# A 232-column form for the last two-tile block of an expert, in a graph-attention and mixture-of-experts kernel

## The diff under test

A last block of two tiles whose second tile holds at most 104 rows (232 in both) becomes kind 3. For it TensorE runs a block with 232 columns in place of 256: the up-projections move 232 columns, and the down-projection of the second tile loads 104 columns of weights in place of 128 and still moves 256. The other engines treat kind 3 as kind 1 and work on 256 columns. TensorE's outer loop now turns once for each expert of three tiles or of kind 3, its body holds a fourth block form, its count of digits has three more register operations in a block, and the loop (124 KB of instructions) is placed at the head of a fetch line. VectorE computes the kinds with three more operations.

```diff
+    FEW = 2 * P - 24
...
         def final_kind(eng, regs):
-            return eng.snap(regs[1], min_val=0, max_val=2)
+            return eng.snap(regs[1], min_val=0, max_val=3)
...
-                with dve.If(kind != 1):
+                with dve.If((kind & 1) != 1):
...
                 link(dve.tensor_scalar(kind[:, :], rest[:, :], P / 2, 2.0, ALU.is_le, ALU.mult))
-                link(dve.tensor_scalar(kind[:, :], kind[:, :], -1.0, None, ALU.add))
+                link(dve.tensor_scalar(rest[:, :], rest[:, :], float(FEW - P), 2.0, ALU.is_le, ALU.mult))
+                link(dve.tensor_scalar(rest[:, :], rest[:, :], 1.0, None, ALU.add))
+                link(dve.tensor_tensor(kind[:, :], kind[:, :], rest[:, :], ALU.subtract))
                 link(dve.tensor_tensor(kind[:, :], kind[:, :], odd[:, :], ALU.mult))
-                link(dve.tensor_scalar(kind[:, :], kind[:, :], 1.0, None, ALU.add))
+                link(dve.tensor_tensor(kind[:, :], kind[:, :], rest[:, :], ALU.add))
+                link(dve.tensor_scalar(odd[:, :], kind[:, :], 1.0, None, ALU.not_equal))
...
             pe.reg_alu(even, kind, 1, ALU.bitwise_and)
+            pe.reg_alu(part, kind, 1, ALU.logical_shift_right)
+            pe.reg_alu(part, part, 1, ALU.bitwise_xor)
+            pe.reg_alu(even, even, part, ALU.bitwise_and)
...
             with pe.If(odd_ones > 0):
-                with pe.Fori(0, odd_ones):
+                with nc.Fori(0, odd_ones, engines=[pe.engine], head_slot={pe.engine: 0}):
                     twos()
                     with pe.If_eq(kind, 2):
                         routed(WIDE, count_odd, NARROW)
                     with pe.Else():
-                        routed(WIDE, count_odd)
+                        with pe.If_eq(kind, 3):
+                            routed(2, count_odd, FEW)
+                        with pe.Else():
+                            routed(WIDE, count_odd)
```

More of the change, by code:

```diff
@@ L525, in expert @@
                     add_tile(q)
-                with pool.If(final_kind(pool, regs) != 1):
+                with pool.If((final_kind(pool, regs) & 1) != 1):
                     add_tile(2)
@@ L748, in expert @@
                     pass
-                with act.If(kind != 1):
+                with act.If((kind & 1) != 1):
                     routed(WIDE, e, nxt, fresh, None)
@@ L1495, in next_digit @@
                 elif step == 4 * (REGS - 1) + 3:
+                    pe.reg_alu(part, kind, 1, ALU.logical_shift_right)
+                elif step == 4 * (REGS - 1) + 4:
+                    pe.reg_alu(part, part, 1, ALU.bitwise_xor)
+                elif step == 4 * (REGS - 1) + 5:
+                    pe.reg_alu(even, even, part, ALU.bitwise_and)
+                elif step == 4 * (REGS - 1) + 6:
                     pe.reg_alu(part, digits[0], 2, ALU.logical_shift_right)
-                elif step == 4 * (REGS - 1) + 4:
+                elif step == 4 * (REGS - 1) + 7:
                     pe.reg_alu(part, part, (1 << (DIGIT - 2)) - 1, ALU.bitwise_and)
-                elif step == 4 * (REGS - 1) + 5:
+                elif step == 4 * (REGS - 1) + 8:
                     pe.reg_add(part, part, even)
-                elif step == 4 * (REGS - 1) + 6:
+                elif step == 4 * (REGS - 1) + 9:
                     pe.reg_mul(part, part, ends)
-                elif step == 4 * (REGS - 1) + 7:
+                elif step == 4 * (REGS - 1) + 10:
                     pe.reg_add(twos_to, twos_to, part)
-                elif step == 4 * (REGS - 1) + 8:
+                elif step == 4 * (REGS - 1) + 11:
                     pe.reg_sub(twos_left, twos_to, twos_done)
```

## The program it belongs to

```python
def _swiglu(x, w1, w2, w3):
    a = x @ w1
    return a * jax.nn.sigmoid(a) * (x @ w2) @ w3

gate_out = x @ gate_w + routing_bias
top_v, top_i = jax.lax.top_k(gate_out, K)                       # K = 4, E = 16
chosen = jax.nn.one_hot(top_i, E, dtype=x.dtype).sum(axis=-2)
masked = jnp.where(chosen > 0, gate_out, NEG)
weights = jax.nn.softmax(masked, axis=-1) * chosen
out = _swiglu(x, sw1, sw2, sw3)
for e in range(E):
    out = out + _swiglu(x, w1[e], w2[e], w3[e]) * weights[..., e:e + 1]
```

## Where the time went without the edit

| | |
|---|---|
| median of 3 runs | 923.3 us (923.23 to 925.56) |
| the profiled execution's own time | 925.39 us |
| its span | 923.5 us |
| TensorE matmul busy | 888.4 us (96%) |
| VectorE busy | 605.9 us (66%) |
| ScalarE busy | 492.5 us (53%) |
| GpSimd busy | 164.4 us (18%) |
| share of TensorE in the chain of waits | 86% |
| granted TensorE clock, mean | 0.994 of full speed |
| instruction queues of the DMA | 35 packets, 0.45 MB |

### One profiled run, no edit

How to read it: one execution, slowest core, us unless ns; L and a number is a source line. 1 busy time by engine, 2 the same in 40 slices (tenths; PEclk the granted TensorE clock), 3 DMA queues, 4 the chain that set the end, 5 groups by cost and what they waited for, 6 DMA issues and landing times.

```text
span 923.5 us, 20549 instructions
## 1 busy us (share of the span) xinstructions
PE 888.4 (96%) x6350; PEld 858.7 (93%) x6350; DVE 605.9 (66%) x1278; ACT 492.5 (53%) x968; POOL 164.4 (18%) x144
## 2 busy tenths in 40 slices
PE   6999997999989989999999999999999999999998
PEld 5888886999989989999999999999999999999997
DVE  5576769773555564468646875665778677767774
ACT  2565224333445544467545775555667666656573
POOL 2100031047700120102110111111020112102020
PEclk9999999999999999999999999999999999999999
DMA  9990322323452352137514774351477667646422
GB/s 349 317 255 1 103 70 80 129 78 110 121 169 68 86 140 49 28 96 197 147 30 118 205 194 127 85 158 36 133 203 201 158 178 198 180 128 159 125 68 78
DMA packets 65087, 123.69 MB, mean 134 GB/s; under 512 B 7330, under 2 KB 36852, under 8 KB 65020
## 3 DMA queue, kind: packets, MB, share of 16 engines
q1 hardware_dynamic: 44588, 99.52, 36.0%
q0 software_dynamic: 10064, 12.89, 7.8%
q10 hardware_dynamic: 10400, 10.83, 4.1%
HBM read 97.79 MB, written 26.60 MB: 135 GB/s over the span
## 4 chain that ended last, share of the span: by engine, by line
PE 86%; DVE 6%; issue 3%; DVEq 2%; DMA 0%; ACT 0%; SPq 0%; ACTq 0%
PE bank L1312 48%; PE bank L1323 16%; PE bank L1331 8%; PE bank L1238 6%; PE bank L1286 5%; PE bank L1267 2%; DVE xTl L902 1%; PE bank L1204 1%; DVEq L354 1%; DVE w_low L908 1%; DVE hid L1077 1%; DMA cv<-in_attn_cols 0%; DVE ysb L1120 0%; ACT hh L656 0%; PE bank L1209 0%
## 5 line engine op out<-in xcount | busy, mean ns | idle before, releaser
L1312 PE MATMUL bank<-xTh,w_high 128*128 128x256 f32 (+5 forms) x1144 | 257.4, 306 | 17.0 <-DVE hid L1077 8.4
L1312 PE MATMUL bank<-xTl,w_high 128*128 128x256 f32 (+5 forms) x1144 | 249.6, 300 | 0.5 <-DVE xTl L902 0.5
L1312 PE MATMUL bank<-xTh,w_low 128*128 128x256 f32 (+5 forms) x1144 | 249.9, 300 | 0.0
L656 ACT ACTIVATE hh<-hid 128x256 fp32r<-128x256 f32 (+3 forms) x286 | 130.6, 457 | 178.7 <-PE bank L1331 123.9
L1067 DVE TENSOR_TENSOR hl<-hid,hh 128x256 fp32r<-128x256 f32 (+3 forms) x286 | 136.0, 476 | 132.7 <-ACT hh L656 127.8
L1077 DVE TENSOR_TENSOR hid<-hid,bank 128x256 f32<-128x256 f32 (+3 forms) x286 | 134.8, 471 | 110.6 <-PE bank L1312 106.5
L1312 PEld LDWEIGHTS bank<-xTh,w_high 128*128 128x128 f32 (+1 forms) x1144 | 179.9, 187 | 23.6 <-DVE hid L1077 10.9
L511 POOL DMA_INDIRECT token_sums<-ysb,dest x51 | 91.1, 1786 | 557.4 <-DVE ysb L1120 417.4
L1312 PEld LDWEIGHTS bank<-xTl,w_high 128*128 128x128 f32 (+1 forms) x1144 | 184.2, 186 | 1.4 <-DVE xTl L902 0.9
L1312 PEld LDWEIGHTS bank<-xTh,w_low 128*128 128x128 f32 (+1 forms) x1144 | 184.8, 187 | 0.5
L908 DVE TENSOR_TENSOR w_low<-stage,w_high 128x768 fp32r<-128x768 f32 (+1 forms) x190 | 182.4, 960 | 0.1
(11 more groups left out here) (165 smaller groups left out, 578.0 us busy)
## 6 DMA issues: line engine op xcount, KB each, us to landing
stage<-in_w_ffn SPq DMA_DIRECT2D x180, 384.0 KB, 3.2
expert_inputs<-fill SPq DMA_DIRECT2D x19, 546.0 KB, 12.1
xg<-expert_inputs ACTq DMA_DIRECT2D x23, 409.5 KB
adj_sb<-in_adjT SPq DMA_DIRECT2D x1, 7744.0 KB, 24.0
stage<-in_w_ffn SPq DMA_DIRECT2D x18, 304.0 KB, 3.7
token_sums<-ysb ACTq DMA_DIRECT2D x3, 384.0 KB, 2.9
out<-token_sums SPq DMA_DIRECT2D x1, 1152.0 KB
xres<-in_x SPq DMA_DIRECT2D x2, 512.0 KB, 5.0
```

Source lines behind the costliest of these rows:

```text
L656: act.activation(hh[0:r, c % 2, 0:n], hid[0:r, c % 2, 0:n], ACT.Copy).then_inc(hh_ready, 1)
L1312: last = pe.matmul(ps[bank[c % 2]][0:r, 0:n], w[:, o:o + r], x[:, k, 0:n], start=(s == 0), stop=(s == len(terms) - 1))
```

## Expected

The prediction took the tensor engine, busy for 96% of the span, to bound the routed stage. It summed 923.3 - 8 (fewer columns) + 2 (code entries, longer loop) = 917.3 us, range 911 to 940.

## Measured

Change in run time: +19.6%.

The changed kernel took 1106.4 us (median of 4 runs, 1104.74 to 1108.05) against 924.4 us before (median of 4 runs); the ratio is 1.196 (95% interval 1.194 to 1.198). It is 182 us slower.

The account below looks back on a forecast made before the run.

Parts of the forecast that it names:

- one first entry: TensorE's loop: first entries into more code and the loop's growth cost 2 us, for one 4.2 us issue gap at most.
- 2 us for the longer loop: TensorE's outer loop: the term added against the gain for first entries into more code and the loop's growth, 2 us.
- milder counter-case: TensorE's loop: longer, it misses code at each of 14 turns by 2 us or more, ending near 945 us.
- The price of a column: Twelve up-matmuls: 0.0053 us a column, so 0.13 us less at 232 columns than at 256.
- 8 experts took the form and not 7: Routed two-tile last blocks: an estimated 7 of 9 experts have at least 24 empty rows and take the new form.
- nine of the eleven chunks: Up-projections of a block: nine of eleven gain, as TensorE sometimes waits for VectorE's first product; 1.15 us a block.
- the 8 us forecast: Up-projections at 232 columns in the routed stage: 1.15 us saved a block, times 7, 8 us.
- The strongest counter-case: Up-matmuls below 256 columns: at four times the column price a block loses 35 us, kernel near 1,170 us; no separate chance.

## Review

### Why the prediction was wrong

The prediction was 917.3 us, faster, with a range of 911 to 940 us. The kernel took 1106.4 us against 924.4, a ratio of 1.196.

**The main cause is the length of TensorE's loop.** It grew from 94 to 124 KB, its code was then no longer kept from turn to turn, and TensorE stood still at most returns to the loop's head while pages of 16 KB arrived. The step was shown with a loop of three forms, padded by instructions that never run, so that everything that is executed stayed the same: 109 KB took 944.8 us and 116 KB took 1210.2 us, in one run each. In the changed kernel the instruction queue carried 115 packets in place of 20, and TensorE's waits for "issue", for which the profile shows no cause, were 176.7 us in place of 4.4. That is 172 us for 95 pages more, 1.8 us a page, and the pair of 109 and 116 KB gives the same: 231 us for 126 pages.

**The step that failed: code fetch was priced as one first entry.** The prediction saw one gap of 4.2 us in the trace before in which TensorE waited for nothing that the profile shows, took it for the price of entering new code once, and put down 2 us for the longer loop. The 172 us took the place of these 2 us. The gap before stands at the first return to the loop's head, ahead of a block whose 256-column form had already run:

```profile
274.01 0.48 PE L1312 MATMUL bank<-xTh,w_high 128*128 128x256 f32 x2 [2.67 <-DVE w_low L908]
...
336.21 0.48 PE L1312 MATMUL bank<-xTh,w_high 128*128 128x256 f32 x2 [4.24 <-issue]
```

Which code it waited for is not shown. It came once; in the longer loop such gaps come back at most turns. Before, the remaining turns had hardly a fetch, and this is the line that should have been read: all of 336 to 890 us had only these packets on the instruction queue,

```profile
q8 instruction: 3, 0.05, 0.0%
```

so the 94 KB stayed with the engine. In the changed kernel, 338 to 1073 us:

```profile
q8 instruction: 96, 1.57, 1.1%
```

An absence of fetches said here that the code fits, and asked how much longer it might become before it doesn't. The prediction named a loop that misses at each turn as its milder counter-case, but priced it at 2 us a turn, near 945 us. Of the 14 returns to the head, 11 had gaps of 4.7 to 23.4 us, 151 us in all and nearly 14 us each, as several pages are missing at a time: 9 packets came in the 35 us around the longest.

The Trainium skill ("Runtime: NRT & Kernel Launch", section "Instruction fetch mechanics") gives TensorE 128 KiB of instruction memory, refilled in blocks of 16 KiB as a FIFO, and says that a kernel need not fit since the sequencer streams it. The packets of 16 KB agree. By the 128 KiB a loop of 124 KB would fit; the measured limit lay between 109 and 116 KB, for a loop that starts at the head of a page, and the measurement decides. The same section warns that a taken branch out of a window of two pages forces a fetch; the loop of 94 KB before, with its jumps over whole blocks and 3 packets in 554 us, does not bear that out for TensorE.

**A second cost that the prediction left out: the clock after a gap.** TensorE's busy time rose by 19.2 us, while 8 blocks of 11 chunks moved fewer columns, worth 0.07 us a chunk or 6 us in all. So by this estimate about 25 us are matmuls at a lower clock: in the 8 us behind one gap the granted clock was 0.76, and in the 14 us after that it was 1.00. Idle time of 163.5 us and busy time of 19.2 us make up the 182.7 us of the spans.

**The price of a column was nearly twice too high.** The prediction took a straight line through 384, 320 and 256 columns further down, and expected the twelve up-matmuls of a chunk to take 0.13 us less at 232 columns than at 256. The trace has 1.34 us against 1.41, 0.07 us less. For one matmul that is 111.7 ns where the line gives 107. What keeps it up below 256 columns is not shown by any run. Against that, 8 experts took the form and not 7, one of them with fewer than 128 rows. Only nine of the eleven chunks of a block had been counted, for the waits on VectorE; all eleven at the measured price give 8 x 11 x 0.07 = 6.2 us. With a loop that fits (91 KB, the 320-column form left out), 232 columns in place of 256 gave 7.6 us, of which part may be the granted clock (0.992 against 0.986 in the two profiles). That this is close to the 8 us forecast is luck: errors in the price and in the counts went against each other.

**What of the gain would be left with a short loop.** With the 320-column form left out, the loop of 91 KB and 15 turns had 15.1 us of issue where the loop before, with 7 turns, had 4.4. Of these, 4.3 us are short gaps at eight returns to the head, and the rest are three gaps of 3.2 to 4.2 us, at the first entries and at the end of the loop, in place of one. Other waits shrank, so TensorE's idle time rose by 7.3 us, from 35.1 to 42.4. That is about what the columns gave, so even with a loop that stays with the engine perhaps nothing of the gain would be left.

**The strongest counter-case fell.** This was that a column costs four times as much below 256 columns, which would have shown as about 5 us for twelve matmuls; they take 1.34 us. Its size was not quite consistent either: 5.16 - 1.42 = 3.7 us more in each of eleven chunks is 41 us a block, and not 35.

**The placement did nothing for it.** The changed kernel with its loop left where it falls, and not set at the head of a page, took 1113.6 us in one run, with 17 gaps for 18.

**What stays open.** With seven pages the loop stays and with eight it does not; that one of eight places is taken by a page read ahead would explain it, but no run shows it. Length alone does not set the cost either. With the four forms and all 124 KB, but the new form run only once, the kernel took 958.8 us, with 34.2 us of such gaps; the longest, 12.9 us, came right after the one block of 232 columns. In the changed kernel the returns after a block of 320 columns cost 0.5 to 0.6 us, but for the first, and those after 232 or 384 columns 10.0 us or more; why it goes by form is not shown. The loop of 116 KB had gaps of 9.7 us or more at all 14 returns, and the one of 124 KB at 11, which is where it lost more (148 packets and 1210.2 us against 115 and 1106.4 us); why is open as well.

### What to carry to other kernels

Before a form, a branch or an unrolled copy is added to a loop that runs many times, count the bytes of the loop's body and look at the packets on the instruction queue within the loop's stretch: nearly none meant here that the code was resident, and the cost of leaving that state was paid at most turns, in whole pages, and again in the clock behind the gaps. Here the limit for TensorE's loop lay between 109 and 116 KB, and 6 to 8 us of saved columns were set against 172 us of fetching. If a further form is wanted, weigh what each form saves against the place that it holds: leaving out the 320-column form brought the loop back under the limit, but cost 15 us by its columns, twice what the new form saved.

### What the runs showed of the hardware that was not expected

- With a loop of 109 KB on TensorE the instruction queue carried 22 packets in the whole execution, with one of 116 KB 148, for the same work: 944.8 against 1210.2 us.
- A further page fetched went with 1.8 us of standstill in two pairs of kernels (172 us for 95 packets, 231 us for 126), and with 1.7 and 1.4 us in the changed kernel without the placement (178 us for 104) and with the new form run once (30 us for 21). The longest gap was 24.8 us.
- Twelve float32r matmuls with 128 columns of weights took 1.41 us when they moved 256 columns and 1.34 us with 232, about half of the saving per column that 384, 320 and 256 columns have among themselves.
- The granted clock was 0.71 in the 11 us around a gap and 0.76 in the 8 us behind it.
